# The first V tiles as one batch, and another order of signs, gates and sums around FFN1

### Which function is being tuned?

```python
def attn(x, Wq, Wk, Wv, Wo):          # 16 query heads, 4 key/value heads of 128
    q, k, v = x @ Wq.T, x @ Wk.T, x @ Wv.T
    q, k = rope(q), rope(k)
    qf, kf = elu(q) + 1.0, elu(k) + 1.0
    # over the tokens s: state += k_s v_s^T, z += k_s
    # out_s = (q_s . state) / (q_s . z + 1e-6)
    return out @ Wo.T

def ffn(x, w1, w2, w3):               # 2048 -> 5632 -> 2048
    quantize = lambda w: clip(round(w / (mean(abs(w)) + 1e-8)), -1.0, 1.0)
    x1, x2 = x @ quantize(w1).T, x @ quantize(w2).T
    return (sigmoid(x1) * x2) @ quantize(w3).T

x = x + layernorm(attn(layernorm(x), Wq, Wk, Wv, Wo))
x = x + layernorm(ffn(layernorm(x), w1, w2, w3))
```

### What was edited?

The first four x tiles are loaded with no wait on the casts of Wv; the first four pieces of Wv wait for the first two x tiles instead. The V product of tiles 0 to 3 is made together: for each slice of Wv four matmuls into four PSUM banks. Signs of chunk 0 use two halves of `sgn2`, and two of its four `tern0` are made one iteration later. In FFN1's units with q = 0 the last sign comes ahead of the gates, and in unit 3 `tern(5)` and `sums(2)` come ahead of three VectorE steps.

```diff
@@ SyncE
-            load_pieces(("x", 0))
+            for k, n in enumerate(PC.at[("x", 0)]):
+                if k < 4:
+                    sp.wait_ge(x_ld[k // 2], 16)
+                load_piece(n)
@@ GpSimd's queue
-                if 1 <= i <= 3:
-                    pool.wait_ge(r_act, PC.cast[("wv", 2 * i - 1)])
@@ TensorE
-            for i in range(2):
+            for i in range(4):
                 t1(i)
-                v_unit(i)
-            t1(2)
-            for i in range(2, NT):
+            pe.wait_ge(a_xnt, 8)
+            for d in range(16):
+                if d % 2 == 0:
+                    pe.wait_ge(r_act, PC.cast[("wv", d // 2)])
+                for i in range(4):
+                    mm = pe.matmul(bank(i), xn_all[:, 0, d, 128 * i:128 * i + 128],
+                                   wvb[:, 512 * d:512 * d + 512], start=(d == 0), stop=(d == 15))
+                    if d == 15:
+                        mm.then_inc(a_pv, 1)
+            t1(4)
+            for i in range(4, NT):
@@ ScalarE, the first tiles
-            use_pieces(("x", 0), 0, 2)
             rstd1(0)
-            use_pieces(("x", 0), 2, 4)
+            rstd1(1)
             evict1(0)
-            use_pieces(("x", 0), 4, 8)
-            rstd1(1)
+            rstd1(2)
             evict1(1)
-            copy_v(0)
-            rstd1(2)
-            for i in range(2, NT):
+            use_pieces(("x", 0), 0, 1)
+            rstd1(3)
+            evict1(2)
+            use_pieces(("x", 0), 1, 2)
+            evict1(3)
+            use_pieces(("x", 0), 2, 8)
+            rstd1(4)
+            for i in range(4, NT):
                 if i + 1 < NT:
                     rstd1(i + 1)
                 evict1(i)
-                copy_v(i - 1)
+                for k in (range(4) if i == 4 else [i - 1]):
+                    copy_v(k)
                 use_pieces(("x", i))
@@ ScalarE, signs0
-                after(act, p0_q, n)
-                act.activation(sgn2[:, 0:1024], land0[n % 2], AF.Sign,
+                after(act, p0_q, n - 1)
+                act.activation(sgn2[:, 1024 * (n % 2):1024 * (n % 2) + 1024], land0[n % 2], AF.Sign,
@@ ScalarE, FFN1's units
+                if u >= 4 and hc + 1 < NHC and q == 0:
+                    sign_b(nxt + 1)
                 gate2(u)
                 gate1(u)
-                if u >= 4 and hc + 1 < NHC and q == 0:
-                    sign_b(nxt + 1)
@@ VectorE, the first tiles
-            for i in range(2):
-                stat1(i)
-                norm1(i)
-            stat1(2)
-            for i in range(2, NT):
+            stat1(0)
+            for i in range(NT):
@@ VectorE, the tiles of Wo
                 x1_tile(i - 1)
+                if i == 15:
+                    tern0(2)
+                    tern0(3)
                 stat_o(i, 0)
...
-                if i in (13, 14):
-                    tern0(2 * (i - 13))
-                    tern0(2 * (i - 13) + 1)
+                if i == 13:
+                    tern0(0)
+                    tern0(1)
@@ VectorE, FFN1's units
                 c12(u)
+                if u == 3:
+                    tern(5)
+                    sums(2)
                 c11(u)
                 c22(u)
                 hid2(u)
...
-                if u == 3:
-                    tern(5)
-                    sums(2)
```

More of the change, by code:

```diff
@@ L628, in v_unit @@
                 for d in range(16):
-                    if i == 0 and d % 2 == 0:
-                        pe.wait_ge(r_act, PC.cast[("wv", d // 2)])
                     mm = pe.matmul(bank(i % 2), xn_all[:, i // 4, d, 128 * (i % 4):128 * (i % 4) + 128],
@@ L989, in copy_v @@
                 act.wait_ge(a_pv, i + 1)
-                act.copy(v_all[:, i], bank(i % 2)).then_inc(a_v, 1)
+                act.copy(v_all[:, i], bank(i if i < 4 else i % 2)).then_inc(a_v, 1)
             act.wait_ge(setup, 1)
             act.activation(lnv2, eps_ln, AF.Ln)
-            use_pieces(("x", 0), 0, 2)
             rstd1(0)
-            use_pieces(("x", 0), 2, 4)
+            rstd1(1)
             evict1(0)
-            use_pieces(("x", 0), 4, 8)
-            rstd1(1)
+            rstd1(2)
             evict1(1)
-            copy_v(0)
-            rstd1(2)
-            for i in range(2, NT):
+            use_pieces(("x", 0), 0, 1)
[6 more added lines that the diff above has]
+            for i in range(4, NT):
                 if i + 1 < NT:
@@ L1417, in tern0 @@
                 dve.wait_ge(p0_sgn, n + 1)
-                dve.tensor_tensor(aw(0, n), aw(0, n), sgn2[:, 0:1024], OP.add).then_inc(p0_q, 1)
+                dve.tensor_tensor(aw(0, n), aw(0, n), sgn2[:, 1024 * (n % 2):1024 * (n % 2) + 1024], OP.add).then_inc(p0_q, 1)
             def tern(k):
```

### What does the profiler show before the change?

The page is one execution under the profiler, slowest core; times in us unless marked ns, Lnnn a source line. Parts: engine busy times, 40 slices in busy tenths (PEclk is TensorE's granted clock), DMA queues, the critical chain, the costliest instruction groups (busy, mean ns, idle before and its releaser), DMA issues.

```text
span 2382.2 us, 33928 instructions; the slowest of 8 cores (2373.3 to 2382.2 us)
## 1 busy us (share of the span) xinstructions
PE 2296.7 (96%) x11044; PEld 1048.0 (44%) x11044; DVE 1582.4 (66%) x2043; ACT 1223.5 (51%) x1569; POOL 123.2 (5%) x166
## 2 busy tenths in 40 slices
PE   5999999989998999999999999999999999999997
PEld 2444444434444444444444444444444444444443
DVE  5678987867677677777658888888884333235544
ACT  4647777766656555555556766666663000011222
POOL 1000000000000000000001110110110000000000
PEclk8999999999999999999999999999999999999999
DMA  8899899878864466676546666666665533366764
GB/s 260 261 267 260 254 261 264 257 237 268 286 208 148 174 239 241 235 251 225 191 150 223 217 235 214 235 235 212 234 206 198 184 133 133 121 218 236 265 238 168
DMA packets 95546, 526.53 MB, mean 221 GB/s; under 512 B 10576, under 2 KB 10704, under 8 KB 59536
## 3 DMA queue, kind: packets, MB, share of 16 engines
q1 hardware_dynamic: 71728, 405.60, 52.0%
q0 software_dynamic: 23648, 118.76, 14.5%
HBM read 439.12 MB, written 85.20 MB: 220 GB/s over the span
## 4 chain that ended last, share of the span: by engine, by line
PE 72%; DVE 8%; issue 7%; ACT 6%; DMA 5%; DVEq 0%; ACTq 0%; POOLq 0%; SPq 0%
PE psa L795 24%; PE psa L902 16%; PE psb L795 9%; PE psa L649 8%; PE psb L902 6%; PE psa L734 4%; DMA arena<-w2s 3%; PE psb L734 2%; DVE arena L1251 2%; DMA arena<-x 1%; ACT arena L1094 1%; PE psa L631 1%; DVE arena L1423 1%; DVE arena L1356 1%; DMA arena<-wv 1%
## 5 line engine op out<-in xcount | busy, mean ns | idle before, releaser
L795 PE MATMUL psa<-arena 128*128 128x512 f16 x3520 | 791.4, 380 | 21.7 <-ACT arena L1112 11.7
L795 PEld LDWEIGHTS psa<-arena 128*128 128x128 f16 x3520 | 341.3, 98 | 449.4 <-issue 50.9
L902 PE MATMUL psa<-arena 128*128 128x512 fp8e4 x1760 | 385.2, 379 | 0.7 <-ACT arena L1219 0.7
L795 PE MATMUL psb<-arena 128*128 128x512 f16 x1408 | 325.7, 379 | 0.0
L649 PE MATMUL psa<-arena 128*128 128x512 bf16 x1280 | 309.4, 379 | 2.1 <-DVE arena L1298 2.1
L902 PEld LDWEIGHTS psa<-arena 128*128 128x128 f16 x1760 | 172.2, 98 | 208.6 <-issue 1.3
L795 PEld LDWEIGHTS psb<-arena 128*128 128x128 f16 x1408 | 137.7, 98 | 165.7 <-issue 0.2
L649 PEld LDWEIGHTS psa<-arena 128*128 128x128 bf16 x1280 | 122.1, 98 | 140.4 <-issue 6.0
L1086 ACT ACTIVATE arena<-arena 128x2048 f16<-128x2048 f32 x86 | 171.8, 1998 | 1.0 <-DMA arena<-w1s 1.0
L1094 ACT ACTIVATE arena<-arena 128x2048 f16<-128x2048 f32 x86 | 171.7, 1996 | 0.0
L1125 ACT ACTIVATE arena<-arena 128x512 f32<-128x512 f32 x88 | 55.0, 625 | 213.6 <-DVE arena L1488 213.1
(11 more groups left out here) (145 smaller groups left out, 2512.3 us busy)
## 6 DMA issues: line engine op xcount, KB each, us to landing
arena<-w3s SPq DMA_DIRECT2D x88, 1024.0 KB, 6.0
arena<-w1s SPq DMA_DIRECT2D x90, 512.0 KB, 7.5
arena<-w2s SPq DMA_DIRECT2D x90, 512.0 KB, 6.2
arena<-w1s SPq DMA_DIRECT2D x43, 1024.0 KB, 6.7
arena<-w2s SPq DMA_DIRECT2D x43, 1024.0 KB, 6.4
arena<-hids SPq DMA_DIRECT2D x13, 2816.0 KB, 12.0
arena<-x POOLq DMA_DIRECT2D x32, 1024.0 KB, 8.8
hids<-arena POOLq DMA_DIRECT2D x44, 512.0 KB, 7.6
```

The lines of the kernel that those rows point to most:

```text
L795: mm = pe.matmul(bank(dst), w[:, 128 * d:128 * d + 128], x(d), start=(first and d == 0), stop=(d == 7), skip_group_check=True)
L902: mm = pe.matmul(bank(dst), w, cb[sl][:, k], start=(first and k == 0), stop=(k == KP - 1), skip_group_check=True)
```

### What were the times without the change?

| | |
|---|---|
| median of 3 executions | 2387.95 us |
| the profiled execution | 2383.75 us |
| span of its slowest core | 2382.2 us |
| TensorE matmul busy | 2296.7 us, 96% |
| VectorE busy | 1582.4 us, 66% |
| ScalarE busy | 1223.5 us, 51% |
| TensorE's wait for VectorE ahead of the transposes | 22.1 us in all |
| DMA traffic | 526.53 MB, mean 221 GB/s |
| FFN1's matmuls, first and last start | 739.6 and 1837.2 us |

### What was predicted before the run?

The prediction took TensorE to bound the kernel nearly everywhere, so that only its gaps could be won. Its terms, 5 + 2.5 + 0.5 = 8 us off 2388, gave 2380 us, range 2370 to 2389.

### Did it help?

The edit hardly moved the run time (+0.47%).

The changed kernel took 2403.61 us (median of 5), the kernel before 2387.95 us. The medians include executions in which one die ran at a lower clock; without those the ratio is 1.0047, 95% interval 1.003 to 1.0065. The change made the kernel slower by about 11 us (0.0047 x 2388), where 8 us less was forecast.

The account below looks back on a forecast made before the run.

Parts of the forecast that it names:

- The step that failed: FFN1's chunks with w3: signs reordered remove ScalarE's 0.49 us wait ahead of P6, once in each of 22 chunks; credited nothing.
- a second chain: FFN1's chunks with w3: from product P4 through w3 ternary, gates and sign_a to the snapshot; takes as long as before.
- The strongest way to slower: Batch starts at 31 us with clock 0.50, pieces late, x tiles slip, gates held by sign_b delay products: about 2394 us.
- The batch at the start: Kernel start: x and wv loaded in one burst, last casts at 43 us, fourth V tile near 49: 5 us won.
- The start of FFN1: FFN1's start: two waits for the first sum fall, giving 2.5 and 0.5 us.
- The 2.54 us wait: FFN1's start: the sum of unit 4's weights, moved ahead of two steps, frees 2.54 us.
- the 4.43 us wait: FFN1's start: two tern0 moved behind x1_tile(14) shorten this wait by perhaps 0.5 us.

### Why was the prediction wrong?

**The main cause.** The kernel became slower because the last sign of a chunk, moved ahead of the gates, freed a w1/w2 strip buffer earlier. The 1 MB load into it then started 2.3 us ahead of the store of the w3 sums instead of 3.3 us behind it. On the cores hit hardest the store's median landing went from 4.4 and 4.6 to 7.4 and 7.7 us, over the 7.2 us it has, and VectorE's next conversion waited for it, 12.9 and 16.5 us in all (cores 6 and 7). Through the sums and the snapshot behind that conversion the wait reached TensorE. That move alone in the kernel before made it 0.75% slower (18 us); all of the change but that move made it 0.27% faster (6 us); and with the move kept but the load put back behind the store, the kernel was 0.39% faster than before (interval 0.1 to 0.7%), with 1090.4 to 1091.0 us of FFN1 on every core where the changed kernel had up to 1108.9. The parts add up: +18 - 6 + 0 is near the +11 us measured.

**The step that failed** gave the move "nothing": it takes away TensorE's wait of 0.49 us for ScalarE ahead of P6, but a second chain on VectorE and ScalarE, from P4 to the next P6, is as long. As far as the engines go, this was right: with the load back in its place a chunk with w3 took 25.02 us, as before, and the wait of 0.49 us was gone but one of 0.68 us stood ahead of the next unit's P6. The step followed the engines alone. It didn't ask what ScalarE's earlier end would let start, though the answer was in the traces of before: SyncE's load was issued right behind that sign, and the store stood 3.3 us ahead of it. With an instruction that last reads a buffer, a load moves too.

**The strongest way to slower**, as written, was a late, cold batch together with gates held back by the sign. The batch was late (it began at 36.04 us, not 31) but not cold (clock 1.00), and alone it measured 0.9998; with the load behind the store the held gates cost nothing. Neither is what made the kernel slower.

**The batch at the start** was to give 5 us and gave none: alone it measured 0.9998 (0.9987 to 1.0008). The burst was sized well enough; the last cast ended at 45.5 us (forecast 43) and the DMA ran at 0.99 of its time until 40 us. Missed was the order of ScalarE: the `rstd` of the fifth tile stands behind all casts, so its norm waited 10.78 us, no x buffer came free, and the DMA fell to 0.53 of its time from 40 to 50 us. The ninth x tile was ordered at 48.04 us, before at 49.35, and the last one at 82.89, before at 81.67. The four V tiles were copied by 56.4 us, forecast 49.

**The start of FFN1** was to give 3 us and gave about 6: the kernel with all but the sign's move measured 0.9973 (0.9963 to 0.9984), and the batch in it gives nothing. The mechanism was right, the size was half of what it gave. The 2.54 us wait went as forecast; the 4.43 us wait became 3.08, 1.35 us less where 0.5 was forecast. Another 1.7 us is TensorE's clock, which the sum left out. Windows of core 0, before:

```profile
746.00:756.00 10.00, 10.00 (x46) 5.04 (x46) 7.75 (x12) 6.16 (x8) 0.54 (x1) 0.71 0.21 86
```

After:

```profile
746.00:756.00 10.00, 9.68 (x56) 4.55 (x54) 8.19 (x13) 8.14 (x10) 0.54 (x1) 1.00 0.19 79
```

Before, the granted clock fell to 0.71 on average (between the levels of 1.2 and 2.4 GHz) after the idle 4.43 us, and the next 8 matmuls took 3.57 us; with two short waits it stays at 1.00, and they take 1.89. The sum had counted the wait and not the cold matmuls behind it. The idle 2.54 us was followed by no cold matmuls (32 in 7.07 us). The Trainium skill, "TensorE: Matmul & The Clock Gate", Part 1, has it that the default state is throttled and activity releases it; these rows agree, as the clock before was back at 1.00 from 756 to 766 us, with TensorE busy for 9.24 us of the 10.

### What carries over to other kernels?

When an instruction moves, look up which buffer it is the last to read, which queue waits for that, and what else is in flight when that load starts; a store with a deadline is worth more room than a prefetch. Give a new burst of loads the whole chain behind it: a norm that waits behind casts keeps buffers full, and the DMA falls to half of its time (0.53) just after it was made to run full. An idle stretch of TensorE can cost more than its own length: look at the clock and at the matmuls behind it.

### What did the runs show of the hardware?

A 1 MB load on SyncE's queue and a store of two times 448 KB on GpSimd's slow each other down, and a few microseconds decide: load 3.3 to 3.5 us behind the store, landing 4.3 to 5.0 us (medians by core); 1.75 us behind, 4.9 to 5.6; 2.3 us ahead, 5.4 to 7.7. The store isn't held until the load is through: on core 6 the load landed in 8.5 us (6.7 before), so about 6.2 us after the store's issue, and a store that began only then would by the 4.4 us of before land at some 10.6 us. It landed at 7.4. The Trainium skill, "DMA: Bandwidth & Descriptors", section "Issuing engines are not separate DMA queues", states that transfers started by different engines run on the same 16 DMA engines and interleave. The traces agree: load and store both took longer, and they overlapped.

The cores were hit in pairs, and not always the same ones: 6 and 7 most and 2 and 3 next in the changed kernel, 6 and 7 with 0 and 1 where the sign alone was moved; and one execution of the changed kernel had cores 0 to 5 at 2392 to 2402 us and 6 and 7 at 2369 and 2377. The Trainium skill, "HBM Reference", says under "Specifications (TRN2)" that the two cores of a pair share one memory domain's bandwidth. That fits the pairs, but that the memory is where they collide isn't shown. In the profiles of the three kernels with such waits (the changed one, the sign moved alone, the load held to 1.75 us behind the store), the pairs whose two cores start FFN1 0.2 to 6.7 us apart (each counted from its own first instruction) waited 4.3 to 17.2 us per core, and those 7.3 to 9.1 us apart at most 0.7. That is a correlation over twelve pairs, eight of them hit; which relation of the two cores' times makes a pair collide wasn't tried and stays open.
